# Conv-SSM block on 96 x 96 images: the first convolution moved in among the x jobs of its own image, x jobs leading by 28 instead of 36

## The chip, the cores and the metric

The kernel runs on one core of a Trainium2 chip. The metric is device time in microseconds (us). The core has TensorE (PE) for matmuls and transposes, VectorE (DVE), ScalarE (ACT), GpSimd (POOL), and SyncE (SP), whose queue issues nearly all transfers. TensorE's clock has two levels, 1.2 and 2.4 GHz; the profile gives the granted clock as a share of the full one.

## What is computed

Input x is (8, 96, 96, 256) in f32; L = 9216 tokens per image. A layer norm, a projection to 512 channels, of which 256 go through a depthwise 3 x 3 convolution and silu, then four linear scans over the image (rows and columns, each forward and backward), a gate, a projection back, and the residual.

```
h = (x - mu) * rsqrt(var + LN_EPS) * ln_g + ln_b
x_in, gate = split(h @ w_in + b_in);  gate = sigmoid(gate)
u = silu(depthwise_conv3x3(x_in, conv_w) + conv_b)
# _ssm_scan(s): a_pow = max(exp(t*log(a)), POW_MIN)
#               r = cumsum(s*b / a_pow);  r * a_pow * c + s * d
y_row = bid(rows of u);  y_col = bid(columns of u)   # forward and backward, halved
y = 0.5 * (y_row + y_col) * gate
out = x + y @ w_out + b_out
```

The powers of a enter as a table of ratios, one per channel half (`KH` = 2 halves of 128 channels), that the scans multiply by.

## The kernel before

**Jobs and units.** Tokens are cut into 192 jobs of 384 (24 per image). An *x job* loads 384 tokens, takes their statistics (DVE, `stats`), turns these into scale and bias (POOL), normalises (ACT, L663), transposes (PE, `turn`, L535) into PSUM `ps_g` or `ps_x`, scales into `xt_x` (ACT, L728), projects (PE, `project`, L541), evicts into `xs` with the bias (ACT, L758), and SP stores that to `xin_scratch` in HBM (L345). A *unit* is one channel half of one image, 16 in all. Its convolution is 12 pairs of planes: SP loads 4 shifted copies of some rows into `cb` (`load_rows`, L420), PE runs 24 small matmuls per plane (`conv_plane`, L562), ACT applies silu into `slot` (L684) and copies to the column order `u_col` (`copy_rows`, L696). DVE then scans a unit in 12 steps of 4 scans and 4 additions (L992, L1011, L1021 to L1031), with ratios from `tab`, which SP loads from `ratio_scratch`. A *gate job* repeats the norm for tokens of the image before, makes the gate, multiplies, projects back (L572, L574) and adds the residual.

**Periods.** `run_periods` writes one program per engine, period by period of 12 steps; each engine runs its own list in order, tied to the others by semaphores. Period n scans unit n, convolves unit n+1, and runs 12 x jobs and 12 gate jobs: x job number (n + 3) * 12 + s in step s, so x jobs lead by 36. Periods -3 and -2 hold x jobs only (the first image), period -1 the convolution of unit 0 beside x jobs of image 1, period 0 the first scan. The last x jobs run in period 12; period 13 and 14 have convolution, scan and gate, period 15 scan and gate; a tail of 24 gate jobs follows.

**The front.** All constants are loaded by SP and waited for together (`set_in`). In period -3, DVE, ACT and SP make the ratio table step by step in the tile `hs`: an argument in two DVE instructions (L887, L889), Exp on ACT (L769), a clamp on DVE (L896), and two to four stores of the same part, since `ratio_scratch` holds two copies with a piece repeated at the end (28 stores). In an x step the order on PE is turn, planes, projection, and the turn of the next job follows the projection, in one PSUM tile each.

**Conv input.** SP's `load_conv_input` waits at step 0 and at step 4 of an odd period for half of, and then the whole, image in `xin_scratch`, and loads four pieces a step.

Of the kernel before, what the change touches and what calls it, by code (L numbers as in the profile page):

```python
# [31 lines left out]
P = 128  # L32
# [53 lines left out]
def run_steps(eng, half, straight, step):  # L86

    if straight:
        for s in range(6 * half, 6 * half + 6):
            step(s, s % 2)  # L90
    else:
        with eng.Fori(0, 3) as i:
            for e in range(2):
                step(i * 2 + (6 * half + e), e)


def conv_seq_kernel(nc, x, ln_g, ln_b, w_in, b_in, conv_w, conv_b, a_logit, ssm_b, ssm_c, ssm_d,
# [19 lines left out]
    JOBS = IMAGES * L // JOB  # L117
    LOG_MIN = math.log(POW_MIN)
# [11 lines left out]
    tab_d = nc.dram_tensor("ratio_scratch", [2, KH, P, L + 2 * CH], F32, kind="Internal").ap()  # L130

    ctx = ExitStack()
    with ctx:
# [62 lines left out]
        set_in = sem("set_in")  # L196
        set_steps = sem("set_steps")
# [6 lines left out]
        sel_used = sem("sel_used")  # L204
        zeros_set = sem("zeros_set")
# [15 lines left out]
        x_out = sem("x_out")  # L221
        xin_stored = sem("xin_stored")
# [32 lines left out]
        N_IN = 15  # L255
# [13 lines left out]
        def x_job(n, s):  # L269
            return (n + 3) * PER_UNIT + s  # L270
# [4 lines left out]
        def pair_of(job_of, n, s, e):  # L275

            return (job_of(n, 0) // 2 if isinstance(n, int) else
                    (n + (3 if job_of is x_job else -2)) * HALF) + (s - e) // 2

        FIRST = 2 * PER_UNIT  # L280
# [34 lines left out]
        def stores_up_to(i):  # L315

            return 2 * i + 2 * -(-i // PARTS)

# [4 lines left out]
        def set_up_step(n, s):  # L323


            return (n + 3) * PER_UNIT + s if isinstance(n, int) and isinstance(s, int) and n < -1 else -1

        def xin_image(n, par):
            return (n - par) // 2 + par

        def x_image(n, par):
            return (n - par) // 2 + 1 + par
# [7 lines left out]

        def store_conv_input(eng, n, par, s):

            wait_alone(eng, x_out, finished(x_job(n, s)))
            rows = JOB // (2 * WW)
            eng.dma_start(xin_d[x_image(n, par)].rearrange("p (a r) w -> p a r w", r=HALF_ROWS)  # L345
                          [:, :, bass.ds((s + (1 - par) * PER_UNIT) * rows, rows), :]
# [6 lines left out]
        def _(sp):  # L353
# [17 lines left out]
            for g in range(4):  # L371
                load_x(g, g % 2)
# [825 lines left out]
```

## Time and profile before

| | us |
|---|---|
| median of 3 runs | 3148.26 (3147.64 to 3160.91) |
| the profiled execution | 3149.8 |
| its span | 3148.0 |
| PE busy | 2808.3 (89%) |
| DVE busy | 2748.3 (87%) |
| ACT busy | 1896.3 (60%) |
| POOL busy | 1143.1 (36%) |

The shares are means over stages that differ, so they are read by stretch. The page's strip of 40 slices has PE at 4 to 7 tenths in the first three slices of 79 us, and DVE at 4, 5 and 1 tenths there, against 9 from then on.

### The profile page before, as it was taken

Reading aid. Unit: us, or ns where it says so; the run is one execution under the profiler, and the core shown is the slowest. Engines: PE = TensorE matmul, PEld = TensorE weight load, DVE = VectorE, ACT = ScalarE, POOL = GpSimd, SP = SyncE. Lnnn points to the kernel's source line nnn. Section 1 sums busy time; section 2 is a strip of 40 time slices with the busy share of each in tenths; the row PEclk is TensorE's granted clock in tenths of the full one; section 3 lists DMA queues with packets and bytes.
Section 4 is the critical chain, followed back from the end, with each engine's and each line's share of the span. In section 5 each row is a group of like instructions: output and inputs, shape, how many; then the busy total and the mean of one; then the engine's idle time right before and its main releaser. Section 6 shows DMA issues by size and latency. Waiting matters only on the chain.

```text
span 3148.0 us, 53078 instructions
## 1 busy us (share of the span) xinstructions
PE 2808.3 (89%) x17480; PEld 1642.3 (52%) x17480; DVE 2748.3 (87%) x3224; ACT 1896.3 (60%) x3282; POOL 1143.1 (36%) x1157
## 2 busy tenths in 40 slices
PE   4688676799999999999999999999999988886599
PEld 2343233465655555555555555565555544444377
DVE  4513999999999999999999999999999999999833
ACT  4667354667575766667575767667675735353254
POOL 2322555534363636355333535343443410000000
PEclk8899888999999999999999999999999999999899
DMA  7776787898989898999979898899989897964521
GB/s 242 266 194 178 198 229 209 240 280 259 297 236 306 242 298 253 272 272 269 287 230 308 249 303 247 269 266 273 287 249 299 233 287 205 279 184 162 186 115 66
DMA packets 420324, 765.23 MB, mean 243 GB/s; under 512 B 42048, under 2 KB 282176, under 8 KB 420032
## 3 DMA queue, kind: packets, MB, share of 16 engines
q1 hardware_dynamic: 395840, 695.55, 76.3%
q10 hardware_dynamic: 24192, 66.07, 5.3%
q8 instruction: 148, 2.42, 0.3%
q14 instruction: 144, 1.18, 0.1%
HBM read 521.62 MB, written 239.86 MB: 242 GB/s over the span
## 4 chain that ended last, share of the span: by engine, by line
issue 28%; PE 27%; DVE 19%; POOL 18%; DMA 4%; ACT 3%; SPq 1%; ACTq 0%; POOLq 0%; DVEq 0%
PE ps_o L574 6%; PE ps_c L562 6%; POOL ln_x L839 6%; PE ps_x L541 5%; PE ps_g L541 5%; DVE hs L1029 4%; POOL lt L834 3%; POOL ln_x L841 3%; POOL lt L835 3%; DVE hs L992 2%; DVE hs L1011 2%; DVE slot L992 2%; DMA xg<-in_x_dram 1%; PE ps_x L535 1%; DVE slot L1011 1%
## 5 line engine op out<-in xcount | busy, mean ns | idle before, releaser
L562 PE MATMUL ps_c<-cb,wc 128*32 128x380 f32 (+1 forms) x9216 | 844.6, 502 | 22.3 <-ACT slot L684 22.1
L834 POOL TENSOR_SCALAR lt<-mv 128x3 f32<-128x3 f32 x192 | 200.6, 1045 | 1310.8 <-DVE mv L974 1310.8
L541 PE MATMUL ps_x<-xt_x,w_in_sb 128*128 128x384 f32 x1536 | 566.1, 513 | 55.9 <-ACT xt_x L728 55.9
L574 PE MATMUL ps_o<-w_out_sb,sg 128*128 128x256 f32 x2016 | 549.8, 405 | 0.0
L541 PE MATMUL ps_g<-xt_g,w_in_sb 128*128 128x384 f32 x1440 | 511.4, 498 | 18.1 <-ACT xt_g L721 16.8
L562 PEld LDWEIGHTS ps_c<-cb,wc 128*32 128x32 f32 x9216 | 267.2, 112 | 479.1 <-issue 430.4
L574 PEld LDWEIGHTS ps_o<-w_out_sb,sg 128*128 128x128 f32 x2016 | 439.6, 258 | 70.7 <-issue 29.5
L541 PEld LDWEIGHTS ps_x<-xt_x,w_in_sb 128*128 128x128 f32 x1536 | 285.9, 196 | 325.4 <-issue 115.4
L743 ACT ACTIVATE ps_g<-ps_g,more 128x384 f32<-128x384 f32 x336 | 172.8, 553 | 383.2 <-PE ps_g L541 383.2
L541 PEld LDWEIGHTS ps_g<-xt_g,w_in_sb 128*128 128x128 f32 x1440 | 259.6, 189 | 261.6 <-issue 93.1
L721 ACT ACTIVATE xt_g<-ps_g,cols 128x384 f32<-128x384 f32 x336 | 207.1, 667 | 301.8 <-PE ps_g L535 301.5
L663 ACT ACTIVATE xn_g<-xg,ln_gt 128x256 f32<-128x256 f32 x507 | 267.7, 592 | 186.1 <-DMA xg<-in_x_dram 110.7
L663 ACT ACTIVATE xa<-xa,ln_x 128x256 f32<-128x256 f32 x540 | 284.9, 600 | 145.7 <-POOL ln_ring L844 145.7
L839 POOL TENSOR_TENSOR ln_x<-lt,mhalf 128x3 f32<-128x3 f32 x192 | 338.0, 1760 | 35.1 <-ACT xg L663 11.4
L849 POOL COPY ln_gt<-ln_ring 128x6 f32<-128x6 f32 x192 | 124.4, 648 | 589.0 <-ACT xn_g L663 511.7
L696 ACT ACTIVATE u_col<-slot 128x768 f32<-128x768 f32 x192 | 292.4, 1581 | 0.0
L969 DVE BATCH_NORM_STATS2 bst<-xa 128x6 f32<-128x256 f32 x540 | 193.0, 415 | 109.3 <-DMA xa<-in_x_dram 109.2
L1029 DVE TENSOR_TENSOR hs<-hs,u_col 128x768 f32<-128x768 f32 x192 | 280.4, 1506 | 0.0
L758 ACT ACTIVATE xs<-ps_x,cols 128x384 f32<-128x384 f32 x384 | 199.4, 570 | 108.8 <-PE ps_x L541 80.7
L572 PE MATMUL ps_o<-bo,ones 128*128 128x256 bf16 x576 | 160.6, 279 | 107.6 <-DVE sg L1059 106.3
L684 ACT ACTIVATE slot<-ps_c,cols 128x384 f32<-128x384 f32 x384 | 223.0, 588 | 18.5 <-PE ps_c L562 10.5
L1059 DVE SCALAR_TENSOR_TENSOR sg<-ps_g,sg 128x768 f32<-128x768 f32 x168 | 159.4, 949 | 61.4 <-ACT ps_g L743 50.7
(107 smaller groups left out, 3965.6 us busy)
## 6 DMA issues: line engine op xcount, KB each, us to landing
tab<-ratio_scratch SPq DMA_DIRECT2D x386, 384.0 KB, 5.2
cb<-xin_scratch SPq DMA_DIRECT2D x768, 192.0 KB, 5.2
xin_scratch<-xs SPq DMA_DIRECT2D x192, 384.0 KB, 5.3
xa<-in_x_dram SPq DMA_DIRECT2D x182, 384.0 KB, 4.8
xg<-in_x_dram SPq DMA_DIRECT2D x181, 384.0 KB, 5.6
scan_scratch<-slot SPq DMA_DIRECT2D x84, 768.0 KB, 7.7
sg<-scan_scratch SPq DMA_DIRECT2D x168, 384.0 KB, 4.4
out_dram<-xg ACTq DMA_DIRECT2D x168, 384.0 KB, 5.1
```

The lines of the kernel that those rows point to most:

```text
L541: ins = pe.matmul(ps_t[:, j, 0:JOB], w_in_sb[:, k, first + j * P:first + (j + 1) * P], src[:, k, :], start=(k == 0), stop=(k == KH - 1))
L562: ins = pe.matmul(acc[b][WIDE * g:WIDE * (g + 1), :, lo:hi], wc[:, j, g, dw + 1, b, :], cb[e][:, g, :, lo + dw:hi + dw], start=(dw == 0), ...
L574: ins = pe.matmul(o, parts[k].rearrange("c (p i) -> c i p", i=TILES)[:, t, :], w_out_sb[:, k, :], start=False, stop=(k == KH - 1))
L663: ins = act.activation(dst[:, t, :], src[:, t, :], ACT.Identity, bias=numbers[:, TILES + t:TILES + t + 1], scale=numbers[:, t:t + 1])
L684: ins = act.activation(slotc[j][:, bass.ds(s, 1), :, b, :].rearrange("p o m w -> p (o m) w"), acc[b][:, :, :], ACT.Silu, bias=cb_c[:, j:j ...
L696: act.activation(u_col[:, :, c * CR:(c + 1) * CR].rearrange("p w r -> p r w"), slot[j][:, c * CR:(c + 1) * CR, :], ACT.Copy).then_inc(ucol ...
L721: ins = act.activation(xt_g[:, k, :], ps_g[:, k, 0:JOB], ACT.Identity, bias=b_c[:, k:k + 1], scale=g_c[:, k:k + 1])
L758: ins = act.activation(xs[:, j, :, :, :], ps_x[:, j, 0:JOB].rearrange("p (r a w) -> p a r w", a=2, w=WW), ACT.Identity, bias=bx_c[:, j:j + 1])
L834: pool.tensor_scalar(lt[:, 0, :], mv[:, :, 1], 1.0, LN_EPS, ALU.mult, ALU.add).then_inc(ln_step, 1)
L839: pool.tensor_tensor(ln_x[e][:, 0:TILES], lt[:, 0, :], mhalf[:, :], ALU.pow).then_inc(ln_step, 1)
L969: ins = dve.bn_stats(bst[:, t, :], x_tile(g, e)[:, t, :])
L1029: dve.tensor_tensor(rows, rows, turned, ALU.add).then_inc(u_col_read, 1)
```

## The change

- The periods -3 to -1 are replaced by a written-out `prologue` on every engine, which runs 28 x jobs (`LEAD`): the 24 of image 0 and 4 of image 1. The planes of unit 0 run within it: pair c behind the projection of job 2c+4, and the last behind job 25 (`CONV_AT`).
- In the prologue PE turns job j+1 before it projects job j. Scaled tokens alternate between `xt_x` and `xt_g`, projections between `ps_x` and `ps_o`, evicted rows between `xs` and `sg`. The eviction moves from ACT to DVE (`evict_xs`).
- SP stores job j, and then, at odd j, loads the convolution rows for the pair that PE runs after job j+1.
- ACT issues five of the constant loads; the constants have four semaphores instead of one. The ratio table is made in `hs` and `slot1` and stored once (12 stores); the loads of the next unit's first ratios take them from that unit's table.
- From period 0 on an x job is number n * 12 + 28 + s. Period 12 keeps 12 x jobs, and period 13 has 8, in steps 0 to 7 (`has_x`). `load_conv_input` waits for the very rows that a piece needs, in every step of an odd period.

```diff
@@ -63,9 +63,6 @@
 def run_periods(eng, period, images, loop=True):
 
     last = 2 * images - 1
-    for n in (-3, -2):
-        period(n, n % 2, x=True)
-    period(-1, 1, x=True, conv=True)
     for n in (0, 1):
         period(n, n % 2, x=True, conv=True, scan=True)
     for n in (2, 3):
...
-    period(last - 3, 0, x=True, conv=True, scan=True, gate=True)
-    for n in (last - 2, last - 1):
-        period(n, n % 2, conv=True, scan=True, gate=True)
+    for n in (last - 3, last - 2):
+        period(n, n % 2, x=True, conv=True, scan=True, gate=True)
+    period(last - 1, 0, conv=True, scan=True, gate=True)
     period(last, 1, scan=True, gate=True)
 
...
@@ -115,6 +107,12 @@
     RING = 6 * PER_UNIT
     UNITS = KH * IMAGES
     JOBS = IMAGES * L // JOB
+    IMAGE_JOBS = L // JOB
+
+
+    LEAD = IMAGE_JOBS + 4
+    CONV_AT = {2 * c + 4: c for c in range(PER_UNIT - 1)}
+    CONV_AT[2 * PER_UNIT + 1] = PER_UNIT - 1
     LOG_MIN = math.log(POW_MIN)
     PARTS = HALF
...
-    tab_d = nc.dram_tensor("ratio_scratch", [2, KH, P, L + 2 * CH], F32, kind="Internal").ap()
+    tab_d = nc.dram_tensor("ratio_scratch", [KH, P, L], F32, kind="Internal").ap()
 
     ctx = ExitStack()
     with ctx:
...
@@ -267,7 +270,11 @@
                 eng.sem_inc(passed, 1)
 
         def x_job(n, s):
-            return (n + 3) * PER_UNIT + s
+            return n * PER_UNIT + (LEAD + s)
+
+        def has_x(n, s, more=0):
+
+            return not isinstance(n, int) or x_job(n, s) + more < JOBS
 
         def g_job(n, s):
             return (n - 2) * PER_UNIT + s
...
+        def first_xs(j):
+
+            return (xs[:, :, :, :, :].rearrange("p k a r w -> p k (a r w)"), sg[:, :, :])[j % 2]
+
+        def first_xt(j):
+
+            return (xt_x, xt_g)[j % 2]
+
+        def first_ps(j):
+
+            return (ps_x, ps_o)[j % 2]
+
+        def table(i):
+
+            whole = hs[:, :] if i < PARTS else slotf[1]
+            return whole[:, i % PARTS * TP:(i % PARTS + 1) * TP]
 
...
+            def prologue():
...
+                for j in range(LEAD):
+
+                    if j == 0:
+                        sp.wait_ge(x_turned, finished(0))
+                        load_x(4, 0)
+                    if j + 5 <= LEAD + 1:
+                        sp.wait_ge(x_turned, finished(j + 1))
+                        load_x(j + 5, (j + 5) % 2)
+                    sp.wait_ge(x_out, finished(j))
+                    sp.dma_start(xin_rows(j // IMAGE_JOBS, j % IMAGE_JOBS),
+                                 first_xs(j).rearrange("p k (a t) -> p k a t", a=2).rearrange("p k a t -> p (k a) t")
+                                 ).then_inc(first_stored[j % 2], 16)
+                    c = CONV_AT.get(j + 1)
+                    if c is not None:
+                        if c == 0:
+                            sp.wait_ge(zeros_stored, 16 * KH)
+                        last = min(2 * c + 2, IMAGE_JOBS - 1)
+                        for e in range(2):
+                            sp.wait_ge(first_stored[e], ((last - e) // 2 + 1) * 16)
+                        if c >= 2:
+                            sp.wait_ge(conv_done, plane_done(2 * (c - 2) + 1))
+                        load_rows(0, 0, c, c % 2)
+                    if 6 <= j < 6 + 2 * PARTS:
+                        i = j - 6
+                        sp.wait_ge(tab_made, i + 1)
+                        sp.dma_start(tab_d[i // PARTS, :, i % PARTS * TP:(i % PARTS + 1) * TP], table(i)
+                                     ).then_inc(tab_stored, 16)
+                    if j == 6 + 2 * PARTS:
+                        sp.wait_ge(tab_stored, 2 * PARTS * 16)
+                        for k in range(2):
+                            sp.dma_start(tab[:, k, :], tab_d[0, :, k * CH:(k + 1) * CH]).then_inc(tab_loaded[k], 16)
+                    if j == LEAD - 2:
+                        sp.wait_ge(conv_done, plane_done(2 * (PER_UNIT - 2) + 1))
+                        load_rows(0, 1, 0, 0)
+                for e in range(2):
+                    sp.wait_ge(first_stored[e], LEAD // 2 * 16)
 
...
                 def load_conv_input(s, e):
 
-                    if isinstance(s, int) and s == PER_UNIT - 1:
-                        image = (n - par) // 2 + 1
-                        if static and n == -2:
-                            sp.wait_ge(zeros_stored, 16 * IMAGES)
-                        else:
-                            wait_alone(sp, conv_done, plane_done(2 * ((n + 1) * PER_UNIT + s) - 1))
-                        wait_alone(sp, xin_stored, (image * (L // JOB) + 3) * 16 + 16)
-                        load_rows(image, par, 0, 1 - e)
-                    elif conv:
-                        image = xin_image(n, par)
-                        if isinstance(s, int) and s == 0:
-                            wait_alone(sp, xin_stored, (image * (L // JOB) + L // JOB // 2) * 16 + 16)
-                        if isinstance(s, int) and s == 4:
-                            wait_alone(sp, xin_stored, (image + 1) * (L // JOB) * 16 + 16)
-                        wait_alone(sp, conv_done, plane_done(2 * ((n + 1) * PER_UNIT + s) - 1))
-                        load_rows(image, 1 - par, s + 1, 1 - e)
+                    following = s == PER_UNIT - 1
+                    c = 0 if following else s + 1
+                    fresh = (par == 0) if following else (par == 1)
+                    image = (n - par) // 2 + (1 if following else par)
+                    last = min(2 * c + 2, IMAGE_JOBS - 1)
+                    if fresh and not (static and image * IMAGE_JOBS + last < LEAD):
+                        wait_alone(sp, xin_stored, xin_count(image * IMAGE_JOBS + last))
+                    wait_alone(sp, conv_done, plane_done(2 * ((n + 1) * PER_UNIT + s) - 1))
...
                     def load_tab(k):
-                        pr = n * (2 * PER_UNIT) + (s * 2 + (2 + k))
-                        wait_alone(sp, scan_b, pr + 1)
-                        sp.dma_start(tab[:, k, :],
-                                     tab_d[half, par, :, bass.ds((s * 2 + (2 + k - PER_UNIT * half)) * CH, CH)]
+                        i = s * 2 + (2 + k)
+                        whose = par if i < 2 * PER_UNIT else 1 - par
+                        if static and n == UNITS - 1 and i >= 2 * PER_UNIT:
+                            return
+                        wait_alone(sp, scan_b, n * (2 * PER_UNIT) + (i + 1))
+                        sp.dma_start(tab[:, k, :], tab_d[whose, :, i % PER_UNIT * CH:(i % PER_UNIT + 1) * CH]
                                      ).then_inc(tab_loaded[k], 16)
...
+            def prologue():
+
+                pe.wait_ge(job_in, 16 * JOB_IN)
+                pe.wait_ge(x_norm, finished(0))
+                turn(ps_g, x_tile(0, 0), x_turned)
+                pe.wait_ge(taps_in, 16 * TAPS_IN)
+                select_weights()
+                for j in range(LEAD):
+                    if j + 1 < LEAD:
+                        pe.wait_ge(x_norm, finished(j + 1))
+                        pe.wait_ge(x_evac, finished(j))
+                        turn(ps_g, x_tile(j + 1, (j + 1) % 2), x_turned)
+                    pe.wait_ge(x_evac, finished(j))
+                    if j >= 2:
+                        pe.wait_ge(x_out, finished(j - 2))
+                    project(first_ps(j), first_xt(j), 0, x_proj)
+                    c = CONV_AT.get(j)
+                    if c is not None:
+                        if c == 0:
+                            pe.wait_ge(wc_made, 1)
+                        for b in range(2):
+                            conv_plane(-1, 0, c, c % 2, b)
+
+            prologue()
             run_periods(pe, period, IMAGES)
             tail()
...
+            def evict_first(j):
+
+                act.wait_ge(x_turned, finished(j))
+                if j >= 2:
+                    act.wait_ge(x_proj, finished(j - 2))
+                for k in range(KH):
+                    ins = act.activation(first_xt(j)[:, k, :], ps_g[:, k, 0:JOB], ACT.Identity,
+                                         bias=b_c[:, k:k + 1], scale=g_c[:, k:k + 1])
+                ins.then_inc(x_evac, 1)
+
+            def prologue():
+
+                for i in range(PARTS // 2):
+                    ratios(i)
+                norm_x(0, 0)
+                for i in range(PARTS // 2, PARTS):
+                    ratios(i)
+                act.wait_ge(job_in, 16 * JOB_IN)
+                evict_first(0)
+                norm_x(1, 1)
+                later = {0: (0, 1), 1: (2,), 2: (3,), 3: (4,), 4: (5,)}
+                for j in range(LEAD):
+                    if j + 1 < LEAD:
+                        evict_first(j + 1)
+                    c = CONV_AT.get(j - 1)
+                    if c is not None:
+                        if c == 0:
+                            act.wait_ge(taps_in, 16 * TAPS_IN)
+                            act.wait_ge(zeros_stored, 16 * KH)
+                        for b in range(2):
+                            silu(-1, 0, c, b)
+                    if c == PER_UNIT - 1:
+                        copy_rows(-1, 0, c, False)
+                    if j + 2 <= LEAD:
+                        norm_x(j + 2, j % 2)
+                    if c is not None and c < PER_UNIT - 1:
+                        copy_rows(-1, 0, c, False)
+                    for i in later.get(j, ()):
+                        ratios(PARTS + i)
+
+            prologue()
             run_periods(act, period, IMAGES)
...
+            def evict_xs(j):
+
+                dve.wait_ge(x_proj, finished(j))
+                if j >= 2:
+                    dve.wait_ge(first_stored[j % 2], j // 2 * 16)
+                for k in range(KH):
+                    ins = dve.tensor_scalar(first_xs(j)[:, k, :].rearrange("p (a r w) -> p a r w", a=2, w=WW),
+                                            first_ps(j)[:, k, 0:JOB].rearrange("p (r a w) -> p a r w", a=2, w=WW),
+                                            bx_c[:, k:k + 1], None, ALU.add)
+                ins.then_inc(x_out, 1)
+
+            def prologue():
+
+                stats(0, 0, 0)
+                for i in range(PARTS):
+                    ratios(i)
+                    if i == 1:
+                        make_selectors()
+                    if i in (2, 4):
+                        stats(i // 2, i // 2 % 2, 0)
+                for j in range(LEAD):
+                    if j + 3 <= LEAD + 1:
+                        stats(j + 3, (j + 3) % 2, LEAD // 2)
+                    if j == 0:
+                        ratios(PARTS)
+                    if j < PARTS - 1:
+                        ratios(PARTS + 1 + j)
+                    if j < 2 * PARTS:
+                        clamp_ratios(j)
+                    if j == 1:
+                        make_conv_weights()
+                    {12: make_scales, 13: fold_scales, 14: make_bias_rows}.get(j, bool)()
+                    evict_xs(j)
+
+            prologue()
             run_periods(dve, period, IMAGES, loop=False)
```

On PE the front stood as follows in period -1 (one step, `turn`, two planes, projection):

```order
L535 MATMUL ps_g<-ident,xa 128x128 x6
L562 MATMUL ps_c<-cb,wc 32x384 x4
L562 MATMUL ps_c<-cb,wc 32x4x95 x8
L562 MATMUL ps_c<-cb,wc 32x384 x4
L562 MATMUL ps_c<-cb,wc 32x4x95 x8
L541 MATMUL ps_x<-xt_x,w_in_sb 128x384 x4
```

In the new prologue, from job 4's projection on (L566 is `turn`, L572 `project`, L593 a plane):

```order
L566 MATMUL ps_g<-ident,xa 128x128 x6
L572 MATMUL ps_x<-xt_x,w_in_sb 128x384 x4
L593 MATMUL ps_c<-cb,wc 32x384 x4
L593 MATMUL ps_c<-cb,wc 32x4x95 x8
L593 MATMUL ps_c<-cb,wc 32x384 x4
L593 MATMUL ps_c<-cb,wc 32x4x95 x8
L566 MATMUL ps_g<-ident,xg 128x128 x6
L572 MATMUL ps_o<-xt_g,w_in_sb 128x384 x4
L566 MATMUL ps_g<-ident,xg 128x128 x6
L572 MATMUL ps_x<-xt_x,w_in_sb 128x384 x4
```

The planes moved from between turn and projection to behind a projection, once in two jobs. On SP a step of period -1 was:

```order
L420 DMA cb<-xin_scratch 32x4x384 x4
L363 DMA xa<-in_x_dram 128x768
L345 DMA xin_scratch<-xs 512x1x192
L420 DMA cb<-xin_scratch 32x4x384 x4
L363 DMA xa<-in_x_dram 128x768
```

and two jobs of the new prologue are, with the ratio store at the end of each (L385 loads tokens, L432 stores projected rows):

```order
L385 DMA xa<-in_x_dram 128x768
L432 DMA xin_scratch<-sg 512x1x192
L397 DMA cb<-xin_scratch 32x4x384 x4
L448 DMA ratio_scratch<-hs 128x1536
L385 DMA xa<-in_x_dram 128x768
L432 DMA xin_scratch<-xs 512x1x192
L448 DMA ratio_scratch<-hs 128x1536
```

The loads of `cb` stood ahead of the step's store, waiting for PE; now they stand behind the store of the job just projected, once in two jobs.

## Rows read from the trace of the kernel before

**Rows 1.** Windows: start:end, length, busy PE, PEld, DVE, ACT, POOL, clock, DMA share, GB/s.
```profile
2169.25:2342.42 173.17, 169.72 (x1096) 100.15 (x1097) 168.29 (x196) 117.34 (x206) 80.08 (x72) 1.00 0.92 274
2342.42:2516.47 174.05, 169.76 (x1082) 99.98 (x1079) 165.86 (x184) 114.77 (x200) 67.01 (x64) 0.99 0.90 268
2516.47:2669.82 153.35, 133.01 (x930) 76.07 (x928) 152.38 (x123) 74.47 (x120) 13.35 (x12) 0.98 0.86 248
```
**Rows 2.** Timeline, first scan: start, duration, engine, line, operation, operands, [idle before <-releaser].
```profile
293.58 1.76 DVE L992 TENSOR_TENSOR_SCAN hs<-tab,u_col 128x768 f32<-128x768 f32 x1 [5.12 <-ACT u_col L696]
```
**Rows 3.** Windows, the three stretches ahead of the first scan.
```profile
24.00:118.00 94.00, 58.72 (x164) 34.36 (x165) 48.98 (x111) 59.60 (x95) 36.04 (x63) 0.82 0.82 304
118.00:187.00 69.00, 47.91 (x182) 29.42 (x181) 28.66 (x106) 45.03 (x85) 21.07 (x63) 0.95 0.56 179
187.00:293.00 106.00, 96.67 (x767) 43.96 (x769) 16.84 (x72) 73.35 (x123) 19.60 (x60) 0.97 0.75 191
```
**Rows 4.** Timeline, first statistics, then a ratio part and two projections.
```profile
19.22 1.08 DVE L969 BATCH_NORM_STATS2 bst<-xa 128x6 f32<-128x256 f32 x3
20.40 0.31 DVE L974 BATCH_NORM_AGGREGATE mv<-bst 128x2 f32<-128x6 f32 x3
...
61.54 2.85 PE L541 MATMUL ps_x<-xt_x,w_in_sb 128*128 128x384 f32 x8 [2.99 <-ACT xt_x L728]
...
62.74 0.98 DVE L887 TENSOR_SCALAR hs<-u_col,more 128x1536 f32<-128x1536 f32 x1
...
63.76 0.96 DVE L889 TENSOR_SCALAR hs<-hs 128x1536 f32<-128x1536 f32 x1
...
65.36 1.48 ACT L769 ACTIVATE hs<-hs 128x1536 f32<-128x1536 f32 x1
...
66.88 1.02 DVE L896 TENSOR_SCALAR hs<-hs,more 128x1536 f32<-128x1536 f32 x1 [2.16 <-ACT hs L769]
...
68.02 5.49 PE L541 MATMUL ps_x<-xt_x,w_in_sb 128*128 128x384 f32 x8 [2.98 <-ACT xt_x L728]
```
**Rows 5.** Tile cb, 184 to 294 us: loads of convolution rows, issue to landing.
```profile
DMA to landing us min/median/max: 2.9/4.0/8.0
```
**Rows 6.** Timeline, convolution weights; far later a VectorE pair that reads PSUM.
```profile
129.22 6.15 DVE L940 TENSOR_TENSOR wc<-ident,ps_c 32x384 f32<-32x384 f32 x12
...
2990.77 1.02 DVE L1149 SCALAR_TENSOR_TENSOR slot<-ps_g,slot 128x384 f32<-128x384 f32 x2 [9.70 <-ACT ps_g L801]
```
**Rows 7.** Timeline of SP's queue in the convolution stage.
```profile
211.30 1.74 SPq L420 DMA_DIRECT2D cb<-xin_scratch  x4
...
215.13 0.55 SPq L345 DMA_DIRECT2D xin_scratch<-xs  x1
```
**Rows 8.** Timeline, convolution stage: planes after a wait, then one whole step.
```profile
199.81 3.55 PE L562 MATMUL ps_c<-cb,wc 128*32 128x384 f32 x24 [2.38 <-ACT slot L684]
...
206.20 0.82 PE L535 MATMUL ps_g<-ident,xa 128*128 128x128 f32 x6
206.95 4.28 PE L562 MATMUL ps_c<-cb,wc 128*32 128x384 f32 x48
...
208.46 1.27 ACT L684 ACTIVATE slot<-ps_c,cols 128x384 f32<-128x384 f32 x2
...
211.16 2.85 PE L541 MATMUL ps_x<-xt_x,w_in_sb 128*128 128x384 f32 x8
213.85 0.82 PE L535 MATMUL ps_g<-ident,xa 128*128 128x128 f32 x6
```
**Rows 9.** Timeline, one plain x job, from projection to projection.
```profile
158.88 2.85 PE L541 MATMUL ps_x<-xt_x,w_in_sb 128*128 128x384 f32 x8 [1.70 <-ACT xt_x L728]
...
162.71 1.23 ACT L728 ACTIVATE xt_x<-ps_g,cols 128x384 f32<-128x384 f32 x2
...
163.82 1.58 ACT L663 ACTIVATE xa<-xa,ln_x 128x256 f32<-128x256 f32 x3
...
164.00 2.85 PE L541 MATMUL ps_x<-xt_x,w_in_sb 128*128 128x384 f32 x8 [1.61 <-ACT xt_x L728]
```
**Rows 10.** Line L345, 600 to 2500 us: stores of projected rows, issue to landing.
```profile
DMA to landing us min/median/max: 4.3/5.4/7.2
```

More of the change, by code:

```diff
@@ L221, in conv_seq_kernel @@
         x_out = sem("x_out")
+        first_stored = [sem(f"first_stored{e}") for e in range(2)]
         xin_stored = sem("xin_stored")
@@ L495, in period @@
                         wait_alone(sp, s_stored[r], n * 16)
-                if static and n == -2:
-                    sp.wait_ge(tab_stored, 16 * stores_up_to(2 * PARTS))
-                    for k in range(2):
-                        sp.dma_start(tab[:, k, :], tab_d[0, 0, :, k * CH:(k + 1) * CH]).then_inc(tab_loaded[k], 16)
             def tail():
@@ L730, in step @@
                         ins.then_inc(x_evac, 1)
+                    if conv and s == HALF and (not static or n >= 1):
+                        for r in range(PIECES // 2, PIECES):
+                            wait_alone(act, s_stored[r], n * 16)
                     if conv and s > 0:
@@ L747, in step @@
                         silu(n, 1 - par, s, 0)
-                    if x and not (final_x and s == PER_UNIT - 1):
+                    if x and has_x(n, s, 1):
                         norm_x(gx + 1, 1 - e)
@@ L764, in step @@
                             copy_rows(n, 1 - par, c, scan)
-                    if 0 <= set_up_step(n, s) < 2 * PARTS:
-                        i = set_up_step(n, s)
-                        part = hs[:, (i % PARTS) * TP:(i % PARTS + 1) * TP]
-                        act.wait_ge(tab_arg, 2 * i + 2)
-                        act.activation(part, part, ACT.Exp).then_inc(tab_exp, 1)
-                run_steps(act, 0, True, step)
-                if conv and (not static or n >= 1):
-                    for r in range(PIECES // 2, PIECES):
-                        wait_alone(act, s_stored[r], n * 16)
-                run_steps(act, 1, True, step)
+                run_steps(step)
             def tail():
@@ L849, in step @@
                         pool.tensor_copy(ln_gt[:, :], ln_ring[:, g % RING, :]).then_inc(ln_copied, 1)
-                for half in range(2):
-                    run_steps(pool, half, True, step)
+                run_steps(step)
+            for g in range(LEAD):
+                numbers(g, g % 2)
             run_periods(pool, period, IMAGES, loop=False)
@@ L1124, in step @@
                         gate_values(gg)
-                    if x and not (final_x and s >= PER_UNIT - 2):
+                    if x and has_x(n, s, 2):
                         stats(gx + 2, e, pair_of(x_job, n, s, e) + 1)
@@ L1128, in step @@
                         pair_adds(s, 1)
-                straight = scan or conv or (static and (n < -1 or n >= UNITS))
-                run_steps(dve, 0, straight, step)
-                run_steps(dve, 1, straight, step)
+                run_steps(step)
                 if scan:
```

249 lines of the change are left out of this document (112 added, 137 removed).

## The prediction

> **What bounds the kernel now.** I read the busy time of each engine by stretch first. From 2169 to 2342 us lies one full period: twelve steps that each carry an x job, two convolution planes, scans and a gate job. TensorE is busy 169.72 of 173.17 us and VectorE 168.29, so there both are full and nothing that only waits matters [rows 1]. The period from 2516.47, which has no x jobs, takes 153.35 us and VectorE fills 152.38 of them: without x work the scans alone bound it [rows 1]. The front of the kernel is different. The first scan starts at 293.58 us, behind an idle VectorE [rows 2]. Ahead of it are three stretches [rows 3]: 24 to 118 us, where twelve x jobs alternate with the making of the ratio table (PE 58.72 of 94 us, granted clock 0.82); 118 to 187, where twelve plain x jobs run (47.91 of 69); and 187 to 293, the convolution of the first half image beside twelve x jobs of the next image (PE 96.67 of 106, VectorE only 16.84). These 293.58 us are a chain of latencies ahead of scans that cannot begin. The change rebuilds this front, and pays for it near the end.
>
> **The work moved out of the front.** 36 jobs become 28. The eight others do not vanish: every period up to 12 has twelve as before, and period 13, which had none, gets eight. A period with x jobs takes 173.17 us and one without 153.35 [rows 1]; 8/12 of the 19.82 between them is 13.2 us. Period 12 also gets back the two statistics groups that it lacked (174.05 us with ten of them) [rows 1], some part of 2 x 1.39 us [rows 4]. I take **+15 us**. The lower bound is the statistics of eight jobs alone on a full VectorE, 8 x (1.08 + 0.31) = 11 us [rows 4]; the upper, with both extra groups in full and a little collision, 18 us. The cover in the new front is idle time of PE and ACT; in period 13 there is none on VectorE.
>
> **The new front, up to the first convolution.** The first statistics stood at 19.22 us, behind all constants [rows 4]. Now the decay constants wait for one transfer on ScalarE's queue. No row shows that; between 5 us and 19.2 I take 9, one transfer of 4.0 us [rows 5] and the short chain behind it. VectorE is then the longest queue. Up to the eviction of job 3 it runs 7 statistics groups (7 x 1.39 = 9.7), the two argument steps of 11 ratio parts (11 x (0.98 + 0.96) = 21.3), 4 clamps (4 x 1.02 = 4.1) [rows 4], the convolution weights (6.15) and 4 evictions. An eviction moved from ScalarE to VectorE has no row; its nearest is the PSUM-reading pair of the same shape at 1.02 us [rows 6], so 4.1. Sum 45.4, from 9 to 54.4; some 3.5 us of waiting for the first two projections, one of which may take 5.49 us at the lower clock (1.2 GHz) instead of 2.85 [rows 4], gives 58 (54 to 68). SP then issues the store of job 3 (0.55), and four loads of convolution rows: 1.74 us for the four, so the last starts 1.3 us after the first, and it lands 4.0 us later [rows 5, 7]. Convolution 0 starts at about 64 us and takes 4.28 [rows 8]: it ends at 68.3. The exponentials on ACT (12 x 1.48 in all [rows 4]) hide beside this queue; the ratio stores (12 instead of 28) lie behind other issues on SP and I cost them at nothing, except in how long a load takes to land.
>
> **The pair, which the front then repeats ten times.** From there two x jobs and one pair of planes form a pattern. A job's chain on the way to the next turn is turn 0.82, scaling 1.23, normalisation 1.58 [rows 8, 9], and every second time the two silu evictions, 1.27 [rows 8], stand between: 4.9 us. The projection now runs beside the scaling and normalising, since the next turn is issued ahead of it; before, they followed one another (a plain job took 5.1 us from one projection to the next) [rows 9]. A turn and a projection of PE are 0.75 + 2.7 us start to start, so PE finishes projection j+1 about 4.9 us after the end of projection j and wants convolution c. Its rows, however, are queued on SP behind the store of job j, which waits for VectorE's eviction of j: 1.0 + 0.1 + 0.55 + 1.3 + L, with L the landing, or 3.0 + L [rows 6, 7]. In the old convolution stage L was 2.9, 4.0, 8.0 (least, median, most) [rows 5]. I take 4.6, above the median because the loads now follow directly behind a 384 KB store, and ratio stores of 768 KB lie beside the first six. So PE stalls 3.0 + 4.6 - 4.9 = 2.7 us per pair, and the pair is 7.6 + 7.65 = **15.25 us** (7.65 is turn, planes and projection, as one old step had it [rows 8]). The bounds of L make it 13.55 to 18.65.
>
> Ten pairs are 152.5 us; convolution 11 follows one job after 10 (7.65), and behind it come a turn, two projections and an eviction (7.2). 68.3 + 152.5 + 7.65 + 7.2 = 235.7. The clock adds to it: in the old stage, after PE had been idle for 2.38 us, 24 plane instructions took 3.55 us, where a full 48 take 4.28, so 1.4 us more [rows 8]. At one such loss in two to three pairs I add 6: **the first scan at 242 us**, 52 us earlier than 293.58.
>
> By the Trainium skill (TensorE: Matmul & The Clock Gate, section "HAM oscillation"), a PE that waits for a DMA ahead of each tile can fall to its lower clock and begin every tile there. The row of 3.55 us shows one case of it. Taken as a rule for every pair it speaks against this change, and its result is the third case below; without it the sum is 6 us less.
>
> **Edits costed at nothing.** Period 0 and 1 start in the same state as before, only earlier. In the full periods an x job leads by 28, so the rows that a convolution wants were stored nearer to it. By the indices, in the tightest step the store was issued one and a half to two steps earlier, over 20 us at 173.17/12 = 14.4 us a step [rows 1], and the slowest such store of the full periods landed in 7.2 us [rows 10]. The new wait on SP is therefore already met; behind it stand the scan-sum load, the next tokens and both ratio loads, which is what would be late. The ratio loads read one copy instead of two, with the same bytes.
>
> **Sum.** -52 + 15 = -37 us against the profiled execution of 3149.8 us (span 3148.0, 1.8 around it): 3113. The median of the three runs is 3148.26, 1.5 below the profiled one, so I forecast **3111 us**; its own range is 3092 to 3135.
>
> **Rivals.** (1) The rows land unseen: were the loads issued early enough (PE slow elsewhere, L at its least and SP ahead), a pair is 4.9 + 7.65 = 12.55 us. Ten of them save 27 us and the clock's 6 go too: 3078 us. For it: landings of 2.9 us do occur [rows 5]. Against: even that least value gives 13.55. I hold 14%. (2) Part of the cover fails: L near 8, the start nearer 68 us, and period 13 at +18: 34 + 10 + 3 us on top, 3158 in full; half of that gives 3134. The ratio stores speak for it, the short stretch that they last against it. 8%, mostly between 3128 and 3145. (3) **Slower**: the granted clock falls in every pair. Then a plane group is 2 x 3.55 = 7.1 and a projection 5.49 [rows 4, 8], and a pair 3.0 + 4.6 + 7.1 + 1.2 + 5.4 = 21.3 us: 6 longer ten times, or 3171 us. It decides from a pair of 19.5 us, where the gain of the front is down to the 15 us of period 13. For it: the ratio stretch had a clock of 0.82, its jobs alternating between 5.49 and 2.85 [rows 3, 4]. Against: PE would be busy 11.2 of 15.25 us, more than the 47.91 of 69 that held 0.95 [rows 3]. 6%. (4) The store wait bites in the full periods after all: seven periods x eleven steps x 1 us would be +77 us, 3188. It takes landings of over 20 us; 2%.
>
> **Numbers.** Forecast 70%, rivals 14, 8, 6 and 2%. The range 3078 to 3138 leaves out the slow cases and the far side of the first. Half a per cent, 16 us, is about what a measurement of this kernel tells from no change: below 3132.5 is faster. That is the forecast, rival 1 and a part of rival 2: 0.86; within it 0.07; slower 0.07.
>
> **What would show it.** In the new profile the first scan stands near 242 us; convolution 0 near 64; pairs of plane groups come every 15 us, and PE's longest wait in them is for rows of the convolution input, 2 to 3 us each, with a granted clock over 0.9. Period 13 takes 166 to 170 us, the full ones what they took before. The forecast is wrong if a pair is bound by another engine (VectorE with its added evictions, or ACT), if the clock is near 0.8 there, or if the full periods move at all: 1 us in each of them is worth a third of the result.

## The result, and the profile after

The changed kernel takes 3142.3 us, the median of 17 runs, against 3148.7 of 17 runs before: a ratio of 0.9974 with a 95% interval of 0.9966 to 0.9982. That is a gain of about 6 us, a quarter of a per cent, where 37 us, over one per cent, was forecast. The time lies above the 3111 us of the forecast and above its whole range, 3078 to 3138.

The page of the changed kernel has PE and VectorE about as busy as before. Its list of the costliest groups (line, engine, operation, operands, busy, mean ns, idle before and what ended it) shows the planes with a wait that they did not have. The second fence is the same group on the page of before:

```profile
PE 2805.7 (89%) x17480; PEld 1636.8 (52%) x17480; DVE 2777.9 (88%) x3280; ACT 1869.4 (59%) x3226; POOL 1188.8 (38%) x1157
...
L593 PE MATMUL ps_c<-cb,wc 128*32 128x380 f32 (+1 forms) x9216 | 859.0, 510 | 72.5 <-DMA cb<-xin_scratch 49.5
```

```profile
L562 PE MATMUL ps_c<-cb,wc 128*32 128x380 f32 (+1 forms) x9216 | 844.6, 502 | 22.3 <-ACT slot L684 22.1
```

The planes now wait 49.5 us for their rows, 43.3 of them in the ten pairs of the front; and at 859.0 us in all they are slower than the 844.6 of before.

The profiled execution of the changed kernel has a span of 3145.7 us. It is the slowest of its 17, so the ledger below shows 2.3 us of gain; the second profile of the same kernel, taken later, has 3140.1. The timeline gives the first scan:

```profile
270.91 1.75 DVE L1088 TENSOR_TENSOR_SCAN hs<-tab,u_col 128x768 f32<-128x768 f32 x1
```

It answers to [rows 2]: 270.91 instead of 293.58 us. The windows of the changed kernel (start:end, length, busy PE, PEld, DVE, ACT, POOL, granted clock, DMA share, GB/s) are the stretch of ten pairs, then periods 0, 11, 12 and 13; the second fence is period 0 of before:

```profile
71.16:256.48 185.32, 129.21 (x761) 59.71 (x762) 59.47 (x187) 76.94 (x131) 36.95 (x100) 0.87 0.63 188
270.91:425.11 154.20, 112.08 (x798) 48.50 (x799) 146.57 (x172) 74.20 (x122) 78.62 (x59) 0.88 0.75 194
2154.50:2327.23 172.73, 169.72 (x1096) 100.14 (x1096) 168.26 (x195) 117.14 (x206) 86.75 (x72) 1.00 0.91 275
2327.23:2505.20 177.97, 172.46 (x1096) 101.60 (x1098) 168.53 (x195) 117.14 (x206) 80.80 (x72) 0.98 0.91 267
2505.20:2668.73 163.53, 156.56 (x1029) 91.38 (x1027) 160.38 (x159) 100.73 (x173) 42.17 (x44) 0.99 0.89 266
```

```profile
293.58:441.56 147.98, 111.53 (x782) 48.27 (x775) 146.55 (x172) 73.88 (x122) 80.38 (x59) 0.87 0.73 190
```

Against [rows 1] and the starts of the other periods of before, the spans differ so:

| stretch | before | after | difference |
|---|---|---|---|
| up to the first scan | 293.6 | 270.9 | -22.7 |
| period 0 | 148.0 | 154.2 | +6.2 |
| periods 1 to 11 | 1900.9 | 1902.1 | +1.3 |
| periods 12 and 13 | 327.4 | 341.5 | +14.1 |
| period 14 | 156.8 | 154.5 | -2.2 |
| period 15 and the tail | 321.4 | 322.4 | +1.0 |

The full periods did not move, as period 11 shows (172.73 against 173.17). The eight moved jobs cost 14.1 us, near the 15 forecast. The front gave 23 us instead of 52, and period 0 took six of them back.

Why the front gave so little stands in one pair. The timeline of the changed kernel, with PE, DVE and SP (L566 turn, L572 projection, L593 planes, L1255 eviction, L432 store of projected rows, L397 loads of convolution rows):

```profile
156.25 6.70 PE L593 MATMUL ps_c<-cb,wc 128*32 128x384 f32 x48 [4.54 <-DMA cb<-xin_scratch]
...
162.88 0.88 PE L566 MATMUL ps_g<-ident,xa 128*128 128x128 f32 x6
163.60 2.75 PE L572 MATMUL ps_o<-xt_g,w_in_sb 128*128 128x384 f32 x8
...
166.38 1.14 DVE L1255 TENSOR_SCALAR sg<-ps_o,cols 128x384 f32<-128x384 f32 x2 [10.43 <-PE ps_o L572]
...
167.48 0.88 PE L566 MATMUL ps_g<-ident,xa 128*128 128x128 f32 x6 [1.14 <-ACT xa L720]
167.55 0.55 SPq L432 DMA_DIRECT2D xin_scratch<-sg  x1
168.20 2.75 PE L572 MATMUL ps_x<-xt_x,w_in_sb 128*128 128x384 f32 x8
168.21 2.26 SPq L397 DMA_DIRECT2D cb<-xin_scratch  x4
...
175.44 5.65 PE L593 MATMUL ps_c<-cb,wc 128*32 128x384 f32 x48 [4.50 <-DMA cb<-xin_scratch]
```

This is the forecast chain link by link. The projection ends at 166.35; eviction, store and the four loads follow, the last of them landing at 175.4; PE has finished the second projection at 170.95 and idles for 4.50 us. Two sizes differ. The wait was put at 2.7 us and is 4.1 to 5.1 in nine of the ten pairs (2.81 in the first). And the planes behind it take 5.65 and 6.70 us, not 4.28; that this is the clock, lost in the wait, is what an experiment below tests. Over the eleven pairs before the last they sum to 67.1 us where 4.28 each would be 47.1. The first of the ten pairs and the two extremes, from the same view:

```profile
83.38 5.60 PE L593 MATMUL ps_c<-cb,wc 128*32 128x384 f32 x48 [2.81 <-DMA cb<-xin_scratch]
...
193.20 7.00 PE L593 MATMUL ps_c<-cb,wc 128*32 128x384 f32 x48 [4.12 <-DMA cb<-xin_scratch]
...
251.12 5.36 PE L593 MATMUL ps_c<-cb,wc 128*32 128x384 f32 x48 [5.07 <-DMA cb<-xin_scratch]
```

The turn and the projection right behind the slow planes are at full speed again (0.88 and 2.75). The landing itself was not unusual. The first line is for all loads of tile `cb` issued from 190 to 262 us, the second for the last two of the four loads at 168.21:

```profile
DMA to landing us min/median/max: 3.8/4.7/6.4
DMA to landing us min/median/max: 4.7/5.0/5.4
```

The median of 4.7 is near the 4.6 that the forecast had taken. But a pair waits for the last of four loads: here it was issued at 170.0 and landed after 5.4 us.

Period 0 shows the second new cost, on SP and DVE:

```profile
271.37 0.54 SPq L432 DMA_DIRECT2D xin_scratch<-sg  x1
...
276.82 1.74 SPq L397 DMA_DIRECT2D cb<-xin_scratch  x4
278.60 0.44 SPq L385 DMA_DIRECT2D xa<-in_x_dram  x1
...
283.94 1.08 DVE L1065 BATCH_NORM_STATS2 bst<-xa 128x6 f32<-128x256 f32 x3 [6.21 <-DMA xa<-in_x_dram]
```

At the end of its prologue SP waits until the store of 271.37 has landed. The token load of job 30 is queued behind that wait, and VectorE, whose program has that job's statistics between two scans, stands idle for 6.21 us. How much of this is the wait and how much the landing itself, the hand-over experiment below tries to tell.

### The profile page after: what moved, and what is told of

It reads as the page before. It is cut to its first block, busy times and chain, and to the rows that moved or that the text cites. A ratio compares the mean times of both kernels' runs of the same rounds, so it can differ in the third digit from the quotient of the medians.

```text
span 3145.7 us, 53103 instructions
## 1 busy us (share of the span) xinstructions
PE 2805.7 (89%) x17480; PEld 1636.8 (52%) x17480; DVE 2777.9 (88%) x3280; ACT 1869.4 (59%) x3226; POOL 1188.8 (38%) x1157
## 4 chain that ended last, share of the span: by engine, by line
issue 33%; PE 25%; POOL 21%; DVE 15%; DMA 4%; ACT 1%; SPq 1%; POOLq 0%; ACTq 0%; DVEq 0%
POOL ln_x L933 7%; PE ps_o L605 7%; PE ps_c L593 6%; PE ps_g L572 5%; POOL lt L928 4%; POOL ln_x L935 4%; PE ps_x L572 4%; POOL lt L929 3%; DVE hs L1125 3%; DMA xg<-in_x_dram 2%; DVE hs L1107 2%; DVE hs L1088 2%; POOL ln_gt L948 2%; POOL ln_ring L938 2%; DVE slot L1088 2%
## 5 line engine op out<-in xcount | busy, mean ns | idle before, releaser
L593 PE MATMUL ps_c<-cb,wc 128*32 128x380 f32 (+1 forms) x9216 | 859.0, 510 | 72.5 <-DMA cb<-xin_scratch 49.5
L928 POOL TENSOR_SCALAR lt<-mv 128x3 f32<-128x3 f32 x192 | 209.1, 1089 | 1377.2 <-DVE mv L1070 1377.2
L593 PEld LDWEIGHTS ps_c<-cb,wc 128*32 128x32 f32 x9216 | 271.9, 114 | 545.2 <-issue 455.6
L572 PE MATMUL ps_g<-xt_g,w_in_sb 128*128 128x384 f32 x1440 | 511.4, 498 | 17.6 <-ACT xt_g L779 16.3
L572 PE MATMUL ps_x<-xt_x,w_in_sb 128*128 128x384 f32 x1424 | 506.2, 499 | 0.0
L572 PEld LDWEIGHTS ps_g<-xt_g,w_in_sb 128*128 128x128 f32 x1440 | 259.6, 189 | 261.3 <-issue 96.5
L572 PEld LDWEIGHTS ps_x<-xt_x,w_in_sb 128*128 128x128 f32 x1424 | 257.9, 190 | 240.8 <-issue 96.5
L933 POOL TENSOR_TENSOR ln_x<-lt,mhalf 128x3 f32<-128x3 f32 x192 | 350.5, 1826 | 16.4 <-ACT xa L720 0.4
L948 POOL COPY ln_gt<-ln_ring 128x6 f32<-128x6 f32 x192 | 131.6, 685 | 493.2 <-ACT xn_g L720 415.2
L935 POOL TENSOR_TENSOR ln_x<-lt,ln_x 128x3 f32<-128x3 f32 x192 | 188.5, 982 | 15.0
```

What stands on the lines that cost most here:

```text
L572: ins = pe.matmul(ps_t[:, j, 0:JOB], w_in_sb[:, k, first + j * P:first + (j + 1) * P], src[:, k, :], start=(k == 0), stop=(k == KH - 1))
L593: ins = pe.matmul(acc[b][WIDE * g:WIDE * (g + 1), :, lo:hi], wc[:, j, g, dw + 1, b, :], cb[e][:, g, :, lo + dw:hi + dw], start=(dw == 0), ...
L928: pool.tensor_scalar(lt[:, 0, :], mv[:, :, 1], 1.0, LN_EPS, ALU.mult, ALU.add).then_inc(ln_step, 1)
L933: pool.tensor_tensor(ln_x[e][:, 0:TILES], lt[:, 0, :], mhalf[:, :], ALU.pow).then_inc(ln_step, 1)
L935: pool.tensor_tensor(ln_x[e][:, TILES:2 * TILES], lt[:, 1, :], ln_x[e][:, 0:TILES], ALU.mult).then_inc(ln_step, 1)
L948: pool.tensor_copy(ln_gt[:, :], ln_ring[:, g % RING, :]).then_inc(ln_copied, 1)
```

## The experiments

**The wait, by earlier loads.** In the prologue the row loads stand ahead of the wait for job j:

```diff
+                    c = CONV_AT.get(j + 1)
+                    if c is not None:
+                        ...
+                        load_rows(0, 0, c, c % 2)
                     sp.wait_ge(x_out, finished(j))
                     sp.dma_start(xin_rows(...), ...)
-                    c = CONV_AT.get(j + 1)
-                    ...
-                        load_rows(0, 0, c, c % 2)
```

> The changed kernel, but in the prologue SP issues the loads of the convolution rows for pair c ahead of its wait for the eviction of job j and of the store of job j, since they need only the stores up to job j-1. In the changed kernel PE waits 4.1 to 5.1 us for those rows in each of eleven pairs, and the planes behind such a wait take 5.4 to 7.0 us instead of 4.28. Theory A (the front is a chain of eviction, store, row loads and planes, and the wait also costs TensorE its clock): the wait goes to nothing, planes fall back to about 4.3 us, a pair goes from 18.4 to about 12.6 us, the first scan from 270.9 to about 207 us, and the run to about 3082 us. Rival B (another engine or the DMA bandwidth bounds the pair, the wait only shows where): the wait turns up in another place, a pair stays over 17 us, the run stays near 3140 us. Rival C (the planes are slow for another reason than the wait): the wait goes, planes stay near 6 us, a pair is near 14.5 us, the run near 3103 us.

Measured: 3080.9 us, ratio 0.9777 (0.9756 to 0.9797). Its timeline:

```profile
104.73 1.75 SPq L397 DMA_DIRECT2D cb<-xin_scratch  x4
107.39 0.55 SPq L442 DMA_DIRECT2D xin_scratch<-sg  x1
...
111.24 4.05 PE L593 MATMUL ps_c<-cb,wc 128*32 128x384 f32 x48 [0.46 <-DMA cb<-xin_scratch]
...
123.26 4.05 PE L593 MATMUL ps_c<-cb,wc 128*32 128x384 f32 x48
...
136.59 4.05 PE L593 MATMUL ps_c<-cb,wc 128*32 128x384 f32 x48 [1.30 <-DMA cb<-xin_scratch]
...
206.36 1.75 DVE L1088 TENSOR_TENSOR_SCAN hs<-tab,u_col 128x768 f32<-128x768 f32 x1
```

These planes are 12.0 and 13.3 us apart (12.7 on average over ten pairs), each 4.05 us long, and the first scan stands at 206.36. Waits of up to 1.5 us for rows are left in six of the pairs. Theory A holds in all three numbers; B and C are out. The loads now stand 2.7 us ahead of the store (104.73 and 107.39) instead of 0.7 us behind it (168.21 and 167.55), and that was worth 61 us.

**The wait, by later planes.** PE runs pair c one job later, ACT likewise; no transfer moves:

```diff
-                    c = CONV_AT.get(j)
+                    c = CONV_AT.get(j - 1)
...
-                    c = CONV_AT.get(j - 1)
+                    c = CONV_AT.get(j - 2)
```

> The changed kernel, but PE runs the planes of pair c one job later (and ACT its silu and copy), with all transfers issued where they were. The loads get one more job, about 3.5 us, to land. Theory A (landing of rows is what the pair waits for): the wait of 4.1 to 5.1 us falls to about 1 us, the clock recovers, a pair is about 13.6 us, the first scan stands near 224 us, the run near 3098 us. Rival B (another bound): the pair stays over 17 us and the run is later by the one job, about 3146 us.

Measured: 3074.7 us, ratio 0.9749 (0.9728 to 0.9770). Timeline and, in the second fence, the window from 70 to 200 us:

```profile
105.46 4.05 PE L593 MATMUL ps_c<-cb,wc 128*32 128x384 f32 x48
107.42 2.22 SPq L397 DMA_DIRECT2D cb<-xin_scratch  x4
109.44 0.87 PE L566 MATMUL ps_g<-ident,xa 128*128 128x128 f32 x6
...
117.43 4.05 PE L593 MATMUL ps_c<-cb,wc 128*32 128x384 f32 x48
...
204.56 1.75 DVE L1088 TENSOR_TENSOR_SCAN hs<-tab,u_col 128x768 f32<-128x768 f32 x1
```

```profile
70.00:200.00 130.00, 117.11 (x830) 60.10 (x823) 59.74 (x188) 82.61 (x140) 36.45 (x100) 0.99 0.88 263
```

No wait for rows is left in the ten pairs, the pair is 11.97 us and the clock 0.99. The expected 13.6 us and 3098 us were too high, though A's direction is right again. One more job was put at 3.5 us; it gives far more. The planes of the pair before run in that time too, so the rows issued at 107.42 are wanted at 117.43, 10.0 us later, where in the changed kernel PE was ready 2.7 us after the issue (168.21 and 170.95).

**The clock apart from the wait.** Four more matmuls on constants fill part of the wait and are overwritten by the planes:

```diff
+                        if c > 0:
+                            pe.wait_ge(silu_done, plane_taken(2 * c - 1))
+                            for i in range(4):
+                                pe.matmul(ps_c[:, 0, 0:JOB], w_in_sb[:, 0, 0:P], w_in_sb[:, 1, 0:JOB],
+                                          start=True, stop=True)
```

> The changed kernel, but ahead of each pair of planes but the first PE runs four additional matmuls of 384 columns on constant operands into the plane's PSUM bank, which the planes then overwrite: about 2.9 us of work inside the wait of 4.1 to 5.1 us. Nothing else changes, and the rows land when they did. Theory A (the wait costs TensorE its clock, and that is why 48 plane instructions take 5.4 to 7.0 us): the planes fall to 4.3 us, a pair from 18.4 to about 16.6 us, the first scan from 271 to about 253 us, the run to about 3124 us. Rival C (the planes are slow for another reason, such as rows still being written or read at the same time): planes stay near 6 us, the run stays within 3 us of 3142 us.

Measured: 3123.2 us, ratio 0.9914 (0.9897 to 0.9932). One pair on PE (L698 is the filler), two later pairs and the first scan, and the window of the pairs:

```profile
114.55 2.74 PE L698 MATMUL ps_c<-w_in_sb 128*128 128x384 f32 x8
119.07 4.05 PE L593 MATMUL ps_c<-cb,wc 128*32 128x384 f32 x48 [1.78 <-DMA cb<-xin_scratch]
...
184.16 5.75 PE L593 MATMUL ps_c<-cb,wc 128*32 128x384 f32 x48 [2.01 <-DMA cb<-xin_scratch]
...
219.24 4.05 PE L593 MATMUL ps_c<-cb,wc 128*32 128x384 f32 x48 [2.46 <-DMA cb<-xin_scratch]
...
256.63 1.75 DVE L1093 TENSOR_TENSOR_SCAN hs<-tab,u_col 128x768 f32<-128x768 f32 x1
```

```profile
71.16:242.00 170.84, 142.14 (x872) 74.52 (x865) 59.46 (x187) 78.69 (x134) 36.97 (x100) 0.98 0.68 203
```

The rows still land late and PE still has nothing useful to do, yet behind the filler the planes are back at 4.05 us in all pairs but one (5.75 at 184.16), the clock at 0.98 instead of 0.87, and the first scan at 256.63 instead of 270.91. Added useless work makes the kernel 19 us faster. So the slow planes come from the wait by way of the clock: rival C would have left them slow. Of the 61 us of the first experiment some 14 to 20 are the clock's. The lower figure is what the first scan gained here; the upper is what the planes of the ten pairs took above 4.05 each (60.8 us instead of 40.5).

**The moved jobs alone.** A lead of 36 in the changed kernel (the base of one semaphore count is raised to keep it positive):

```diff
-    LEAD = IMAGE_JOBS + 4
+    LEAD = IMAGE_JOBS + 12
```

> The changed kernel with a lead of 36 instead of 28: eight more x jobs in the prologue, behind the last planes, and none in period 13. This undoes the move of eight jobs alone. My account of the change says that these jobs cost 14 us in periods 12 and 13: those periods fall from 341.5 to about 327.4 us. In the prologue, where VectorE waits for all of them before the first scan, they cost 8 x 3.7 = 30 us: first scan near 301 us. Sum: +16 us, about 3158 us. Rival (the jobs in period 13 are the cause that the change brings little): the prologue absorbs them at under 1 us each, and the run is faster than the changed kernel by 6 us or more, under 3136 us.

Measured: 3165.1 us, ratio 1.0043 (1.0033 to 1.0054). The first scan, and the windows of periods 12 and 13:

```profile
303.07 1.75 DVE L1088 TENSOR_TENSOR_SCAN hs<-tab,u_col 128x768 f32<-128x768 f32 x1
```

```profile
2362.32:2535.01 172.69, 168.35 (x1082) 98.95 (x1080) 165.82 (x184) 115.02 (x201) 73.21 (x64) 1.00 0.90 270
2535.01:2688.44 153.43, 133.12 (x930) 76.15 (x928) 152.36 (x124) 74.47 (x120) 12.63 (x12) 0.98 0.87 248
```

326.1 us instead of 341.5: the eight jobs cost 15.4 us there (15 forecast). In the front, behind the last planes, they cost 32. The run is 23 us slower than the changed kernel, 7 more than expected; these two stretches explain 17 of them, and the rest is not traced. Moving the jobs to the end is a gain of the change, and the rival falls.

**The hand-over.** SP's wait for the last two stores moves from the end of the prologue to step 1 of period 0:

```diff
+                    if static and n == 0 and s == 1:
+                        for i in range(2):
+                            sp.wait_ge(first_stored[i], LEAD // 2 * 16)
...
-                for e in range(2):
-                    sp.wait_ge(first_stored[e], LEAD // 2 * 16)
```

> The changed kernel itself, on the same chip and in the same rounds as the next three, so that a few microseconds can be read from them: about 3142 us, ratio 0.997.

> The changed kernel, but SP's wait for the last two stores of the prologue (jobs 26 and 27) moves from the end of the prologue to step 1 of period 0. In the changed kernel this wait holds back the token load of job 30, and VectorE, whose program has the statistics of job 30 between the scans, stands idle for 6.21 us. Theory (period 0 became 6.2 us longer for this wait): the loads are issued about 5 us earlier, the idle time falls to about 1 us, period 0 from 154.2 to about 149 us, the run is about 5 us faster than the changed kernel, 3137 us. Rival (the token load is late for its landing beside other transfers): the idle stays near 6 us and the run at 3142 us.

The changed kernel again took 3141.7 us, ratio 0.9974 (0.9965 to 0.9984); with the moved wait 3136.3, ratio 0.9958 (0.9945 to 0.9971). The times are 5 us apart, as expected. The intervals of the ratios overlap, but four of the five runs with the moved wait lie below all ten of the changed kernel. The trace confirms only part of the account. The last line, in a fence of its own, is the changed kernel in this series:

```profile
269.48 2.33 SPq L397 DMA_DIRECT2D cb<-xin_scratch  x4
271.85 0.44 SPq L385 DMA_DIRECT2D xa<-in_x_dram  x1
...
279.05 1.08 DVE L1066 BATCH_NORM_STATS2 bst<-xa 128x6 f32<-128x256 f32 x3 [3.80 <-DMA xa<-in_x_dram]
```

```profile
282.49 1.08 DVE L1065 BATCH_NORM_STATS2 bst<-xa 128x6 f32<-128x256 f32 x3 [5.83 <-DMA xa<-in_x_dram]
```

The token load is issued right behind the row loads, as meant, but now it takes 7.2 us from issue to use, and the idle time falls from 5.83 to 3.80 us, not to 1. Period 0 is 151.9 us against 153.8. So both theories hold a part of the cost: about 2 us of period 0 are the wait's alone.

**Put together.** The planes one job later with the moved wait, and both with the earlier loads as well:

> The planes one job later (3074.7 us alone) and the wait for the last two stores in step 1 of period 0 together. There the idle time before the statistics of job 30 was 3.12 us; 2 to 3 us of it go. About 3072 us, ratio 0.975.

> The planes one job later, the loads of convolution rows ahead of the store, and the moved wait, all together. If rows and planes with one more job already have no wait left, the earlier loads bring nothing: 3072 us, equal to the kernel without them within 2 us. If landing still set part of the pair, a few us less.

3071.8 us, ratio 0.9753 (0.9740 to 0.9765), and 3071.0, ratio 0.9752 (0.9739 to 0.9764). The medians cannot be told apart: once the planes have their job of distance, earlier loads bring nothing that these runs can tell. The idle time at the hand-over is down to 1.64 us in the first of them:

```profile
210.92 1.08 DVE L1066 BATCH_NORM_STATS2 bst<-xa 128x6 f32<-128x256 f32 x3 [1.64 <-DMA xa<-in_x_dram]
```

Both are 70 us below the changed kernel and 78 below the one before.

## Why the prediction was wrong

**What bounds the kernel: right.** The front was a chain of latencies and the full periods did not move (period 11: 172.73 us against 173.17).

**The work moved out of the front: right in its sum, and there partly by luck.** +15 us forecast, +14.1 in the ledger, 15.4 by the lead of 36. VectorE has 160.38 of 163.53 us in period 13, so it is the bound there, as argued. But period 13 grew by 10.2 us where 13.2 were worked out (163.53 lies below the 166 to 170 of the signs), and period 12 by 3.9 where at most 2.8 were. The two errors cancel.

**Up to the first convolution: right within 3 us.** The eviction of job 3 and planes 0 in the changed kernel:

```profile
55.66 1.14 DVE L1255 TENSOR_SCALAR sg<-ps_o,cols 128x384 f32<-128x384 f32 x2
...
64.81 6.35 PE L593 MATMUL ps_c<-cb,wc 128*32 128x384 f32 x48 [7.65 <-issue]
```

VectorE is done with the eviction of job 3 at 56.8 (58 forecast), a little early; the rows take longer than forecast, and planes 0 start at 64.81 (64 forecast). They end at 71.16 (68.3): they too ran slow.

**The pair: the mechanism right, its price wrong. This is the step that failed.** "The pair is 7.6 + 7.65 = 15.25 us": it is 18.5 us, 185.3 for ten where 152.5 were forecast, and above the sum's 15.85 with the clock. It does lie under the upper bound of 18.65, but not for the reason of that bound, which was a landing of 8 us with planes at full clock. Two terms of the sum were mis-sized. The stall, 2.7 us, measured 4.3 on average, 43 us over ten pairs instead of 27. L was taken near the median over all loads, where the last of the four counts (5.4 us in the pair shown), and four issues took 2.26 us instead of 1.74. From the first issue to the last landing the sum had 1.3 + 4.6 = 5.9 us; that pair has 7.2. The eviction took 1.14 us instead of 1.0, and PE was ready 0.3 us sooner than forecast; all of it lengthens the wait. The planes took 6.1 us instead of 4.28. "At one such loss in two to three pairs I add 6": it came in every pair, 18 us over the ten. The reason given for an L above the median, that the loads directly follow a store, has no support either: in the first experiment, with the loads ahead of the store, they landed no faster, though the transfers also followed one another more closely there. From 70 to 190 us:

```profile
DMA to landing us min/median/max: 3.0/5.0/6.8
```

**The clock as a rival.** Rival 3 said that the clock falls in every pair, and it did, to 0.87 over the ten, where a clock over 0.9 was among the signs; but it took the projections to run at 5.49 us as well, and these kept 2.75. Its 21.3 us a pair and 3171 us did not come. By the Trainium skill (TensorE: Matmul & The Clock Gate, section "HAM oscillation") TensorE can begin every tile that stands behind a DMA wait at the lower clock. The trace agrees for the planes: 5.4 to 7.0 us behind waits of 2.8 to 5.1, and 4.05 in all pairs but one when the wait was filled. Rival 3 got 6% because PE's mean share in the pair (11.2 of 15.25 us) was weighed against that of a stretch with clock 0.95. In the ten pairs PE was busy for 129.21 of 185.32 us, much the same share as the 47.91 of 69 there, and had 0.87: the mean share did not tell.

**Edits costed at nothing.** The steps in the full periods: right. "Period 0 and 1 start in the same state as before": wrong for period 0, which grew by 6.2 us. The wait at the end of SP's prologue is in the diff, with the token load behind it, and I did not follow that queue. Moving it gave back only 2 us of period 0; with the planes one job later as well, VectorE's idle time there fell to 1.64 us. The rest of the 6.2 us is not separated.

**Rival 1** (rows land unseen, 12.55 us a pair, 3078 us) is what the first two experiments made of it: 12.7 and 11.97 us a pair, 3081 and 3075 us. The working for it was close; the order on SP excluded it here.

Together: 242 forecast for the first scan, plus 16 for the stalls, 12 for the clock above its 6 and 3 for the late and slow first planes, less 2 of small differences, give 271: 29 us later than forecast. With 6 for period 0, about 2 us of the 37 are left in this profile, as in the ledger; the medians show 6.

## What to carry to other kernels

Where a consumer waits for several transfers issued in a row, price the landing of the last one, from the upper rows of the distribution, with the issue time of all. If TensorE then idles once per round, ask what its clock does in that one wait: of the 29 us that the front lost against the forecast, some 12 were the clock in the pairs, 16 the longer waits. And in an in-order queue, look at what stands ahead of a load only by the order of the program: the row loads needed nothing that the store ahead of them waited for, and moving them, or their consumer by one job, was worth ten times what the whole rebuild had brought.

## What the runs showed of the hardware

One wait of 2.8 to 5.1 us for rows in each pair of 18.5 us went with 48 plane instructions of 5.36 to 7.00 us instead of 4.05, though PE was busy for 70% of the time (129.21 of 185.32 us, granted clock 0.87). With 2.74 us of useless matmuls in the wait, ten of eleven groups took 4.05 us. The length of the last idle time alone does not sort them: 4.05 us stood behind 2.46, and 5.75 behind 2.01. In the changed kernel the full speed was back right behind the planes: the projection that followed them in each of the ten pairs took 2.75 us.

Of four loads of 192 KB issued in a row on SP, the last took longest to land in the pair shown, 5.4 us where the median of such loads was 4.7.
